# Line passes of a four-stage convolution kernel: products in four column groups of 32 with one signal per line, identity product in one matmul of 128

## The chip, the cores and the metric

The kernel runs on the 8 NeuronCores of one Trainium2 chip. Each core works on 4 of the 32 images, with the same program and no exchange between cores. The metric is device time in microseconds (us) of the slowest core, as the median of several runs.

A core has a matrix engine (TensorE, PE in the profile; its weight loads are PEld), a vector engine (DVE), a scalar engine (ACT), GpSimd (POOL) and a queue for transfers (SP). They run on their own and wait for one another by semaphores.

## The reference, cut to what matters

Four layers, each added to its input after a normalisation. The change is in the last, four recurrences over lines of the image: down, up, right, left. `x` has shape (32, 32, 56, 56): image, channel, row, column.

```python
def conv1d(x, w, b):                      # 9 taps over the line, 32 -> 32 channels
    return conv_general_dilated(x, w, padding=[(4, 4)]) + b[None, :, None]

def _scan_fwd(slices, w, b):
    def step(carry, s):
        new = s + relu(conv1d(carry, w, b))
        return (new, new)
    _, out = scan(step, slices[0], slices[1:])
    return concatenate([slices[:1], out])

def _scan_bwd(slices, w, b):
    seg = flip(slices[1:-1])
    _, out = scan(step, slices[-1], seg)
    return concatenate([slices[:1], flip(out), slices[-1:]])

rows = _scan_bwd(_scan_fwd(rows_of(x), w_d, b_d), w_u, b_u)
cols = _scan_bwd(_scan_fwd(cols_of(rows), w_r, b_r), w_l, b_l)
```

Each new line needs the line before it, finished. The recurrence is serial, 55 + 54 + 55 + 54 = 218 lines in all.

## The kernel before

The program has a long first part (layers 1 to 3, mixed, until about 940 us of the span) and `part_spatial`, which ends layer 3 and does layer 4.

**Layout.** A line has 56 positions. They lie in 4 quarters (Q = 4) on the partitions, 32 channels each (C = 32), so all 128 partitions are in use, and 14 positions by 4 images are the 56 float32 values of a line per partition (STEP = 56, B = 4). ROWS_T holds all lines for the two passes over rows, COLS_T those for the two over columns. The text calls the four passes first to fourth; in the code they are p = 0 to 3 of `PASSES`.

**One line.** Line n is accumulated in one of two PSUM banks, CV[n % 2]:

1. `put_slice` (matmuls at L1794) puts the line itself plus the bias into the bank, as a product with the identity `eye`. ACT has written that sum to BIASED well ahead (`add_bias`, L1882). It needs no earlier line, so PE issues it for line k + 1 right behind the products of line k.
2. The products (L1833) add the convolution of the line before: three `band`s, for the quarter's own positions (56 columns of signal) and for the neighbours to either side (52 columns). The weights `wr` of a band are 128 x 128; they are used in two halves of 64 columns (m0 = 0 and 64), which write partitions 0 to 63 and 64 to 127 of the bank.
3. DVE (L1983) takes the larger of the bank and the line's own value, which is the line plus the relu, and writes it back in place. It waits for `s_cv`, PE for the next line's products waits for `s_line`.

After the products and the next identity product PE issues one filler matmul (`keep_warm`, L1782), bfloat16 with 128 weight columns and 448 columns of signal (WARM_WIDTHS), whose result nobody reads. So the order on PE is fixed by the code: products of line k, identity product of line k + 1, filler, products of line k + 1, and so on.

**Around the passes.** Behind the second pass ROWS_T is turned into COLS_T, behind the fourth COLS_T into OUT, in four groups of lines (TURN_GROUPS); ACT does a group of 16 pieces (L1897, L1909) as soon as its lines are done, the third group 7 lines ahead of the pass's end, and half of the last group's pieces after the last line, DVE the other half. Then the sum with X3BC and the store.

```python
n = BASE[p] + k
if n > 1:
    pe.wait_ge(s_line, n - 1)
```

Of the kernel before, what the change touches and what calls it, by code (L numbers as in the profile page):

```python
# [27 lines left out]
BATCH, C, H, W = 32, 32, 56, 56  # L28
B = BATCH // CORES
HW = H * W  # L30
P = 128
# [17 lines left out]
Q = 4  # L49
# [1221 lines left out]
STEP = QB * B  # L1271
# [364 lines left out]
KR = 9  # L1636
BANDS = Q + KR - 1
LINES = H
HALF_M = P // 2

TURN_GROUPS = ((10, 14), (6, 10), (2, 6), (0, 2))

# [7 lines left out]
def part_spatial(nc, I, X2, R, bank, fixed, projection, depthwise, out):  # L1650
# [6 lines left out]
    with ExitStack() as ctx:  # L1657
# [3 lines left out]
        wr = M.sb("wr", [P, 4, BANDS * C])  # L1661
        rb = M.sb("rb", [P, 4])
        BIASED = M.sb("BIASED", [P, 2, HW])
        eye = M.sb("eye", [P, P])
# [18 lines left out]
        VA, CV, IDLE = bank[4], bank[5:7], bank[7]  # L1683
# [18 lines left out]
        s_cv = M.sem("line_conv_done")  # L1702
# [17 lines left out]
        def quarter(k):  # L1720
            return slice(C * k, C * (k + 1))
# [8 lines left out]
        def turn_piece(i, j, group):  # L1730
            lo, hi = group
            src = ROWS_T[quarter(j), :].rearrange("p (hb i wb b) -> p i hb wb b", i=Q, wb=QB, b=B)[:, i, lo:hi]
            to = COLS_T[quarter(i), :].rearrange("p (wb j hb b) -> p j hb wb b", j=Q, hb=QB, b=B)[:, j, lo:hi]
            return to, src
# [14 lines left out]
        with nc.Block() as block:  # L1749
            @block.sync  # L1750
            def _(sp):
                for t, name in later_loads:
                    sp.dma_start(t[:, :], I[name]).then_inc(s_ld, 16)
                sp.wait_ge(s_zero, 1)
                for p in range(4):
                    for j in range(Q):
                        sp.dma_start(wr[quarter(j), p, j * C:(j + KR) * C], I["wr"][p]).then_inc(s_ld, 16)

                sp.wait_ge(s_sum, len(TURN_GROUPS))
                sp.dma_start(outg, OUT[:, :]).then_inc(s_st, 16)  # L1760
                sp.wait_ge(s_st, 16)
# [15 lines left out]
            @block.tensor  # L1777
            def _(pe):
                def keep_warm(n, width=512):

                    for _ in range(n):
                        nc.tensor.matmul(IDLE[:, 0:width], warm[:, 0:P], warm[:, 0:width], start=True, stop=True)  # L1782

                def put_slice(p, k):

                    if p == 2 and k == 1:
                        keep_warm(12)
                        pe.wait_ge(s_turn, len(PIECES) * (len(TURN_GROUPS) - 1) + HALF_PIECES)
                        pe.wait_ge(s_turn2, HALF_PIECES)
                    at = (PASSES[p][1] + k * PASSES[p][2]) * STEP  # L1790
                    n = BASE[p] + k
                    pe.wait_ge(s_pre, n)
                    for m0 in range(0, P, HALF_M):
                        nc.tensor.matmul(CV[n % 2][m0:m0 + HALF_M, 0:STEP], eye[:, m0:m0 + HALF_M],  # L1794
                                         BIASED[:, p % 2, at:at + STEP], start=True, stop=False)

                def average(n, step):

                    if step == 0:
                        pe.wait_ge(s_aggr, B * (n + 1))  # L1800
                    else:
                        pe.wait_ge(s_step, 3 * (n + 1))
                    for j in range(Q):
                        nc.tensor.matmul(VA[quarter(j), B * step:B * (step + 1)], eyeq[:, :],  # L1804
                                         var[:, n, :] if step else mv[:, n, :, 0], start=True, stop=True).then_inc(s_avg, 1)

                average(0, 0)
                depthwise.tensor_rows(pe, D_REST[0], 1, 4)
                average(0, 1)
                depthwise.tensor_rows(pe, D_REST[0], 2, 4)  # L1810
                depthwise.tensor_rows(pe, D_REST[0], 3, 4)
                depthwise.tensor_rows(pe, D_REST[1], 0, 1)

                pe.wait_ge(s_zero, 2)
                keep_warm(WARM_X3)
                average(1, 0)
                average(1, 1)
                keep_warm(WARM_ROWS)

                pe.wait_ge(s_ld, 16 * n_later)  # L1820
                pe.wait_ge(s_rows, B)
                put_slice(0, 1)
                for p, (buf, first, way, steps) in enumerate(PASSES):
                    for k in range(1, steps + 1):
# [3 lines that stand above are left out]
                        at = (first + (k - 1) * way) * STEP  # L1828
                        for band, lo, hi in ((0, 0, QB), (-1, 1, QB), (1, 0, QB - 1)):

                            for m0 in range(0, P, HALF_M):
                                w = wr[:, p, (Q - Q * band) * C + m0:(Q - Q * band) * C + m0 + HALF_M]
                                ins = nc.tensor.matmul(CV[n % 2][m0:m0 + HALF_M, lo * B:hi * B], w,  # L1833
                                                       buf[:, at + (lo + band) * B:at + (hi + band) * B],
                                                       start=False, stop=(band == 1))
                                if band == 1:
                                    ins.then_inc(s_cv, 1)
                        if k < steps:
                            put_slice(p, k + 1)
                        elif p < 3:  # L1840
                            put_slice(p + 1, 1)
                        for width in WARM_WIDTHS:
                            keep_warm(1, width)
# [68 lines left out]
            def _(v):  # L1912
# [63 lines left out]
                for p, (buf, first, way, steps) in enumerate(PASSES):  # L1976
                    for k in range(1, steps + 1):
                        at = (first + k * way) * STEP
                        row = buf[:, at:at + STEP]
                        n = BASE[p] + k  # L1980
                        v.wait_ge(s_cv, P // HALF_M * n)

                        nc.vector.tensor_tensor(row, CV[n % 2][:, 0:STEP], row, ALU.max).then_inc(s_line, 1)  # L1983
                    if p == 1:
                        v.wait_ge(s_line, BASE[2])
                        for i, j in PIECES[:HALF_PIECES]:
                            to, src = turn_piece(i, j, TURN_GROUPS[-1])
                            nc.vector.tensor_copy(to, src).then_inc(s_turn2, 1)
# [143 lines left out]
```

## Time and profile before

| | |
|---|---|
| median of 3 runs | 1190.58 us (1189.02 to 1191.71) |
| the profiled execution | 1191.45 us |
| its span, slowest core (core 4) | 1189.7 us |
| spans of the 8 cores | 1180.8 to 1189.7 us |
| PE busy | 838.3 us, 70% of the span, 6726 records |
| PE weight loads busy | 354.5 us, 30% |
| DVE busy | 853.6 us, 72% |
| ACT, POOL busy | 775.6 us (65%), 719.0 us (60%) |

Times of the trace are microseconds from the span's start; a span is from a core's first instruction to its last. A float32 matmul of the program shows as two matmul records and two load records. In a row, "128*64 128x56 f32" is a weight of 128 rows by 64 columns, and a signal of 128 partitions by 56 columns. The end of a matmul is modelled from its start and length. "Idle before, releaser" names what ended an engine's wait, by the semaphore that came last. The granted clock is given as a share of 2.4 GHz: 1.00 is that level, 0.50 is 1.2 GHz.

### The profile page before, as it was taken

How to read it: one execution, taken by the hardware profiler on the slowest of the kernel's cores; microseconds unless marked ns; L12 is line 12 of the kernel's file. 1: busy time of each engine (PE TensorE's matmuls, PEld its weight loads, DVE VectorE, ACT ScalarE, POOL GpSimd, SP SyncE). 2: the span in 40 equal slices, each digit the busy share in tenths (PEclk: the TensorE clock that was granted, in tenths of full speed). 3: DMA queues.
4: the chain of work that ended last, by engine and by line, in shares of the span. 5: the costliest groups of instructions: out<-in, count | busy, mean ns of one | idle time of the engine just before them, and what ended most of it. 6: DMA issues, size and time to landing. Idle time of an engine off the chain costs nothing. (4 is left out here: it accounts for less than half of the span.)

```text
span 1189.7 us, 19234 instructions; the slowest of 8 cores (1180.8 to 1189.7 us)
## 1 busy us (share of the span) xinstructions
PE 838.3 (70%) x6726; PEld 354.5 (30%) x6733; DVE 853.6 (72%) x941; ACT 775.6 (65%) x1710; POOL 719.0 (60%) x466
## 2 busy tenths in 40 slices
PE   0998646656557666766766676566467889999995
PEld 0443211211112112211221221122112347776773
DVE  4253159899999999999999999999999562222222
ACT  1256668777776777787678678777765239646176
POOL 5100149999998898899889888988998400000001
PEclk9999758888777788888888888887778989999998
DMA  6800186766876666667666676776666000000001
GB/s 149 168 1 1 49 182 152 170 154 155 186 169 150 161 153 154 155 158 174 156 156 160 152 157 141 166 174 156 155 156 128 19 5 3 3 2 2 2 3 55
DMA packets 45300, 136.60 MB, mean 115 GB/s; under 512 B 12728, under 2 KB 18738, under 8 KB 44946
## 3 DMA queue, kind: packets, MB, share of 16 engines
q1 hardware_dynamic: 45202, 135.36, 50.2%
q8 instruction: 53, 0.87, 0.3%
q14 instruction: 45, 0.37, 0.1%
HBM read 107.81 MB, written 16.11 MB: 104 GB/s over the span
## 5 line engine op out<-in xcount | busy, mean ns | idle before, releaser
L703 POOL TENSOR_TENSOR a_arena<-a_arena 128x896 f32<-128x896 f32 x223 | 433.9, 1958 | 70.5 <-PE k_bank L861 32.9
L1157 DVE TENSOR_TENSOR_SCAN a_arena<-k_pair,a_arena 128x898 f32<-128x898 f32 x224 | 447.3, 2012 | 8.2 <-ACT k_pair L1038 7.8
L1038 ACT ACTIVATE k_pair<-a_arena,a_a_neg 128x448 f32<-128x448 f32 x448 | 264.8, 623 | 95.1 <-DVE a_arena L1157 88.4
L847 PE MATMUL k_bank<-a_B,a_sel 96*128 96x448 bf16 x224 | 95.4, 426 | 232.0 <-DVE a_arena L1143 174.0
L1143 DVE TENSOR_TENSOR a_arena<-k_bank,a_arena 128x896 f32<-128x896 f32 x140 | 150.9, 1078 | 44.4 <-PE k_bank L847 26.0
L1220 POOL TENSOR_TENSOR a_arena<-a_BS,a_arena 128x896 f32<-128x896 f32 x84 | 151.9, 1808 | 15.1 <-ACT a_BS L1012 6.7
L1775 POOL TENSOR_TENSOR d_OUT<-d_OUT,d_X3BC 128x896 f32<-128x896 f32 x3 | 6.3, 2084 | 221.0 <-ACT d_OUT L1909 221.0
L861 PE MATMUL k_bank<-a_arena,k_ksel 128*32 128x448 f32 x896 | 129.2, 658 | 1.6 <-DVE a_arena L703 1.6
L847 PEld LDWEIGHTS k_bank<-a_B,a_sel 96*128 96x128 bf16 x224 | 23.5, 105 | 321.0 <-DVE a_arena L1143 207.6
L1782 PE MATMUL k_bank<-d_warm 128*128 128x448 bf16 (+1 forms) x263 | 91.4, 375 | 0.3 <-issue 0.2
L247 PE MATMUL k_bank<-a_arena 96*128 96x448 f32 x168 | 69.4, 569 | 31.2 <-DMA a_arena<-a_arena 31.2
L1455 PE MATMUL k_bank<-k_X,k_w_d 64*64 64x208 f32 (+7 forms) x414 | 86.6, 386 | 0.0
L312 ACT ACTIVATE k_X<-a_XH 32x112 f32<-32x112 f32 x112 | 45.2, 404 | 57.1 <-DVE a_XH L357 54.5
L1983 DVE TENSOR_TENSOR d_ROWS_T<-k_pair,d_ROWS_T 128x56 f32<-128x56 f32 x109 | 23.6, 217 | 77.2 <-PE k_pair L1833 77.2
L1983 DVE TENSOR_TENSOR d_COLS_T<-k_pair,d_COLS_T 128x56 f32<-128x56 f32 x109 | 23.6, 217 | 76.8 <-PE k_pair L1833 76.8
L1012 ACT ACTIVATE a_BS<-k_bank 128x448 f32<-128x448 f32 x84 | 45.2, 539 | 47.5 <-PE k_bank L847 47.5
L1794 PE MATMUL k_pair<-d_BIASED,d_eye 128*64 128x56 f32 x872 | 63.4, 224 | 1.2 <-ACT d_BIASED L1882 1.2
L1833 PE MATMUL k_pair<-d_COLS_T,d_wr 128*64 128x52 f32 (+1 forms) x1308 | 60.9, 228 | 0.0
L1833 PE MATMUL k_pair<-d_ROWS_T,d_wr 128*64 128x52 f32 (+1 forms) x1308 | 60.9, 228 | 0.0
L797 PE MATMUL k_bank<-a_arena,a_w_dtp 128*128 128x448 f32 x56 | 51.8, 1028 | 6.4 <-DVE a_arena L1109 6.4
L352 DVE TENSOR_TENSOR a_arena<-k_bank,a_arena 128x448 f32<-128x448 f32 x28 | 17.4, 624 | 53.4 <-PE k_bank L247 53.4
L852 PE MATMUL k_bank<-a_arena,a_diag_d 128*128 128x448 f32 x56 | 29.1, 602 | 37.4 <-ACT k_XM L1002 37.4
(195 smaller groups left out, 1466.9 us busy)
## 6 DMA issues: line engine op xcount, KB each, us to landing
a_arena<-dd_scratch SPq DMA_DIRECT2D x112, 448.0 KB, 8.3
a_arena<-c_scratch SPq DMA_DIRECT2D x224, 224.0 KB, 5.9
dd_scratch<-a_arena SPq DMA_DIRECT2D x28, 448.0 KB, 2.5
a_arena<-a_XH SPq DMA_DIRECT2D x112, 56.0 KB, 8.1
a_arena<-a_arena SPq DMA_DIRECT2D x12, 232.0 KB, 12.1
a_arena<-a_arena SPq DMA_DIRECT2D x12, 174.0 KB, 15.1
a_arena<-cw_scratch SPq DMA_DIRECT2D x4, 392.0 KB, 8.0
c_scratch<-a_CR SPq DMA_DIRECT2D x28, 56.0 KB, 7.9
```

The costliest lines, as they stand in the source:

```text
L247: ins = nc.tensor.matmul(CV[u % 3][:, 0:CHW], wconv[:, kw, :], stv[:, i, c * ROWS:(c + 1) * ROWS, kw:kw + W], start=(kw == 0), stop=(kw == 2))
L703: eng.tensor_tensor(HC[:, gu % 4, :, :], HS[:, gu % UNITS_M, :, 1:], CS[:, g % C_SLOTS, gu % HALF_UNITS, :].unsqueeze(1).to_broadcast([P, ...
L847: nc.tensor.matmul(BK[:, 0:T], sel[:, u, :], B3[:, k % 2, :], start=True, stop=True).then_inc(s_bsp, 1)
L861: ins = nc.tensor.matmul(Y[C * q:C * (q + 1), 0:T], ssum[:, :], HC[:, gu % 4, q % DG, :], start=False, stop=(pair % NG == NG - 1))
L1038: ins = nc.scalar.activation(decays(gu, dg), DDB[:, k % 2, br * DG + dg, 0, :], ACT.Exp, scale=a_neg[:, a:a + 1])
L1143: nc.vector.tensor_tensor(DB[:, gu % DB_SLOTS, :, 1:], BK[:, 0:T].unsqueeze(1).to_broadcast([P, DG, T]), DDB[:, k % 2, br * DG:(br + 1) * ...
L1157: nc.vector.tensor_tensor_scan(h, pairs[gu % 2][:, DA_AT:DA_AT + DG * T1], b, 0.0, ALU.mult, ALU.add).then_inc(s_scan, 1)
L1220: nc.gpsimd.tensor_tensor(DB[:, gu % DB_SLOTS, :, 1:], row.unsqueeze(1).to_broadcast([P, DG, T]), DDB[:, k % 2, br * DG:(br + 1) * DG, 1, ...
L1455: ins = nc.tensor.matmul(to[:, :, w0 * B:w1 * B], w_d[src, t, dst], rhs[:, :, (w0 + band) * B:(w1 + band) * B], start=(n == 0), stop=(n == ...
L1782: nc.tensor.matmul(IDLE[:, 0:width], warm[:, 0:P], warm[:, 0:width], start=True, stop=True)
L1794: nc.tensor.matmul(CV[n % 2][m0:m0 + HALF_M, 0:STEP], eye[:, m0:m0 + HALF_M], BIASED[:, p % 2, at:at + STEP], start=True, stop=False)
L1833: ins = nc.tensor.matmul(CV[n % 2][m0:m0 + HALF_M, lo * B:hi * B], w, buf[:, at + (lo + band) * B:at + (hi + band) * B], start=False, stop ...
```

## The change

The products of a line use the weights in four pieces of 32 columns in place of two of 64: 12 matmuls in place of 6. `s_cv` is raised once a line, by the last of the 12, in place of twice by the two of the last band, and DVE waits for n in place of 2 n. The identity product is one matmul with all 128 columns of `eye` in place of two with 64. Nothing else differs; the filler stays.

```diff
-                    for m0 in range(0, P, HALF_M):
-                        nc.tensor.matmul(CV[n % 2][m0:m0 + HALF_M, 0:STEP], eye[:, m0:m0 + HALF_M],
-                                         BIASED[:, p % 2, at:at + STEP], start=True, stop=False)
+                    nc.tensor.matmul(CV[n % 2][:, 0:STEP], eye[:, :], BIASED[:, p % 2, at:at + STEP], start=True, stop=False)
...
-                            for m0 in range(0, P, HALF_M):
-                                w = wr[:, p, (Q - Q * band) * C + m0:(Q - Q * band) * C + m0 + HALF_M]
-                                ins = nc.tensor.matmul(CV[n % 2][m0:m0 + HALF_M, lo * B:hi * B], w,
+                            for m0 in range(0, P, C):
+                                w = wr[:, p, (Q - Q * band) * C + m0:(Q - Q * band) * C + m0 + C]
+                                ins = nc.tensor.matmul(CV[n % 2][m0:m0 + C, lo * B:hi * B], w,
                                                        buf[:, at + (lo + band) * B:at + (hi + band) * B],
                                                        start=False, stop=(band == 1))
-                                if band == 1:
-                                    ins.then_inc(s_cv, 1)
+                        ins.then_inc(s_cv, 1)
...
-                        v.wait_ge(s_cv, P // HALF_M * n)
+                        v.wait_ge(s_cv, n)
```

PE's own list of instructions shows one line in each version, from the filler to the next filler, where "32x56" is a result of 32 partitions by 56 columns. Before (filler at L1782, products at L1833, identity at L1794):

```order
L1782 MATMUL k_bank<-d_warm 128x448
L1833 MATMUL k_pair<-d_ROWS_T,d_wr 64x56 x2
L1833 MATMUL k_pair<-d_ROWS_T,d_wr 64x52 x4
L1794 MATMUL k_pair<-d_BIASED,d_eye 64x56 x2
L1782 MATMUL k_bank<-d_warm 128x448
```

And changed, where the same three lines of code are L1781, L1830 and L1792:

```order
L1781 MATMUL k_bank<-d_warm 128x448
L1830 MATMUL k_pair<-d_ROWS_T,d_wr 32x56 x4
L1830 MATMUL k_pair<-d_ROWS_T,d_wr 32x52 x8
L1792 MATMUL k_pair<-d_BIASED,d_eye 128x56
L1781 MATMUL k_bank<-d_warm 128x448
```

The order is the same. Of the 9 matmuls of a line 8 had 64 weight columns and the filler 128; now 12 of 14 have 32, and the identity has the filler's 128.

## Rows read from the trace of the kernel before

**Rows 1.** Stretches: busy us (x records) of PE, PEld, DVE, ACT, POOL; clock, DMA.
```profile
975.00:1073.60 98.60, 98.44 (x1853) 70.05 (x1854) 23.64 (x110) 70.92 (x171) 0.00 (x0) 1.00 0.01 2
...
1077.40:1176.00 98.60, 98.54 (x1850) 69.95 (x1849) 23.66 (x110) 50.15 (x149) 4.17 (x2) 1.00 0.01 3
```

**Rows 2.** Line L1983: ns min/median/max, first and last start; its waits and its waiters.
```profile
L1983 DVE TENSOR_TENSOR d_ROWS_T<-k_pair,d_ROWS_T x109: 215/217/218, 975.7 to 1073.3; 128x56 f32<-128x56 f32 x109
...
  PE k_pair L1833: 154.0, 218
...
  PEld k_pair L1833: 43.3, 216
```

**Rows 3.** Waits, 975 to 1176 us: us in total, times, longest.
```profile
PE k_pair L1794 <- ACT d_BIASED L1882: 1.2, 2, 0.9
```

**Rows 4.** Timeline of one line: start, us, engine, line, form, count [idle before <-releaser].
```profile
1000.36 0.43 PEld L1833 LDWEIGHTS k_pair<-d_ROWS_T,d_wr 128*64 128x64 f32 x12 [0.20 <-DVE d_ROWS_T L1983]
1000.36 0.56 PE L1833 MATMUL k_pair<-d_ROWS_T,d_wr 128*64 128x56 f32 x12
...
1000.75 0.29 PE L1794 MATMUL k_pair<-d_BIASED,d_eye 128*64 128x56 f32 x4
1000.97 0.10 PEld L1782 LDWEIGHTS k_bank<-d_warm 128*128 128x128 bf16 x1
1000.97 0.36 PE L1782 MATMUL k_bank<-d_warm 128*128 128x448 bf16 x1
1000.99 0.22 DVE L1983 TENSOR_TENSOR d_ROWS_T<-k_pair,d_ROWS_T 128x56 f32<-128x56 f32 x1 [0.69 <-PE k_pair L1833]
1001.26 0.26 PEld L1833 LDWEIGHTS k_pair<-d_ROWS_T,d_wr 128*64 128x64 f32 x6 [0.20 <-DVE d_ROWS_T L1983]
```

**Rows 5.** Timeline at 944.2 us: four matmuls of 32 columns, then 64-column loads.
```profile
944.21 0.24 PE L1804 MATMUL k_pair<-d_mv,k_ksel 128*32 128x4 f32 x8 [1.32 <-DVE d_mv L1917]
944.38 0.19 PEld L1455 LDWEIGHTS k_bank<-k_X,k_w_d 64*64 64x64 f32 x4
```

**Rows 6.** Timeline, PE alone, 1000.35 to 1000.38 us: the first round of the products.
```profile
1000.36 0.27 PE L1833 MATMUL k_pair<-d_ROWS_T,d_wr 128*64 128x56 f32 x2
```

**Rows 7.** Timeline, PE alone, around 341.03 us: first round, then both rounds.
```profile
341.03 0.58 PE L861 MATMUL k_bank<-a_arena,k_ksel 128*32 128x448 f32 x4
...
341.03 0.96 PE L861 MATMUL k_bank<-a_arena,k_ksel 128*32 128x448 f32 x8
```

**Rows 8.** Lines L861 and L1804 in those stretches: ns min/median/max.
```profile
L861 PE MATMUL k_bank<-a_arena,k_ksel x8: 539/551/563, 341.0 to 341.4; 128*32 128x448 f32 x8
...
L1804 PE MATMUL k_pair<-d_mv,k_ksel x8: 172/183/193, 944.2 to 944.3; 128*32 128x4 f32 x8
```

**Rows 9.** Timeline, PE alone, 944.20 to 944.24 us: the first round there.
```profile
944.21 0.21 PE L1804 MATMUL k_pair<-d_mv,k_ksel 128*32 128x4 f32 x4 [1.32 <-DVE d_mv L1917]
```

**Rows 10.** Stretches around those rows; columns as in rows 1.
```profile
340.00:342.00 2.00, 2.00 (x20) 0.78 (x21) 1.97 (x3) 1.78 (x4) 1.28 (x1) 1.00 1.04 214
944.00:946.00 2.00, 1.79 (x16) 0.84 (x16) 0.68 (x5) 0.23 (x2) 1.00 (x2) 1.00 0.26 53
```

**Rows 11.** Timeline, PE alone, 308.2 us: two groups of two rounds each.
```profile
308.20 0.60 PE L832 MATMUL k_bank<-a_TEMPS,a_w_out 128*32 128x112 f32 x8
308.60 0.60 PE L832 MATMUL k_bank<-a_arena,a_skip_w 128*32 128x112 f32 x8
```

**Rows 12.** Timeline, loads alone, 340.15 to 341.06 us; L1455's signal has 56 columns.
```profile
340.19 0.30 PEld L1455 LDWEIGHTS k_bank<-k_X,k_w_d 128*128 128x128 f32 x2
340.34 0.16 PEld L847 LDWEIGHTS k_bank<-a_B,a_sel 96*128 96x128 bf16 x1
340.74 0.09 PEld L815 LDWEIGHTS k_bank<-a_B,a_minus_eye 32*32 32x32 bf16 x1 [0.23 <-issue]
```

**Rows 13.** Timeline, ACT alone, 1160 us to the end.
```profile
1169.64 13.42 ACT L1909 ACTIVATE d_OUT<-d_COLS_T 32x224 f32<-32x224 f32 x24 [4.33 <-DVE d_COLS_T L1983]
```

**Rows 14.** Line L1897, ACT's pieces of the turn: ns min/median/max, starts.
```profile
L1897 ACT ACTIVATE d_COLS_T<-d_ROWS_T x56: 292/387/390, 1038.3 to 1076.1; 32x224 f32<-32x224 f32 x48, 32x112 f32<-32x112 f32 x8
```

More of the change, by code:

```diff
@@ L1638 @@
 LINES = H
-HALF_M = P // 2
 TURN_GROUPS = ((10, 14), (6, 10), (2, 6), (0, 2))
```

## The prediction

> **What bounds the kernel now.** I read the windows first. The two long line stretches take 98.6 us each, so about 197 of 1190 us, and the granted clock is 1.00 in both, the 2.4 GHz level [rows 1]. PE is busy nearly throughout, DVE for a quarter of the time. Nothing outside these stretches is touched by the change.
>
> Then DVE's own line with its waits: DVE waited for PE at all 218 lines, and PE's product loads for DVE at 216 of them [rows 2]. So a line is a closed loop between two engines. The 109 updates of the first two passes start from 975.7 to 1073.3, which is 97.6 / 108 = **0.904 us** a line. The waits of all engines name ACT's bias only twice, at the start of a turn or pass, for 1.2 us in all [rows 3]; it runs far ahead otherwise.
>
> Then one line of it, in order of time [rows 4]. At 1000.36 the product loads start, and the product records end 0.56 later, at 1000.92. DVE starts 0.07 after that, takes 0.217 [rows 2], ends at 1001.21, and the next product load starts 0.05 later. That is the chain the waits show. But PE has its own chain. The identity records end at 1000.75 + 0.29 = 1001.04; the filler's load, which needs the other division of the array (128 weight columns and not 64), starts at 1000.97, 0.07 before that end. The filler matmul ends at 1000.97 + 0.36 = 1001.33; the next product load, with the division changed back, starts at 1001.26, again 0.07 before. The same 0.07 stands where four 32-column matmuls are followed by 64-column ones: an end at 944.45, a load at 944.38 [rows 5]. So each change of division costs PE a drain, and **PE and DVE are ready for the next line at the same moment**. The profile names DVE as the releaser, yet PE has no slack: whatever is added between the last product and the next line's first load lengthens every line.
>
> **The products.** A float32 matmul leaves two records, one after the other on its columns, and matmuls on different column groups run side by side. Before, 6 matmuls of 64 columns make 6 rounds of two records; after, 12 matmuls of 32 columns make 6 rounds of four. So the rounds stay six, and what changes is the length of one. Now: 0.56 in all less 0.27 for the first round leaves 0.29 for five, 0.058 each [rows 4, 6]. Rows with four column groups of 32 exist. With 448 columns of signal the first round takes 0.58 and the second ends at 0.96, so 0.38 a round; the first record alone takes 0.563, so the four tiles lie 0.02 apart [rows 7, 8]. With 4 columns of signal eight records are done in 0.24 and four in 0.21, which is 0.03 a round, and the first record takes 0.193 [rows 5, 8, 9]. Both stand at a clock of 1.00 [rows 10]. From the two, a column of signal costs (0.563 - 0.193) / 444 = 0.83 ns, and 448 of them 0.373; the 0.38 leaves under 0.01 of overhead a round, and I take 0.003.
>
> A round of 56 columns is then 0.050 and of 52 columns 0.046, above the 0.03 that a round takes with next to no signal. The products take 0.193 + 52 x 0.00083 = 0.236 for the first record, 0.050 + 4 x 0.046 for five more rounds, 0.02 for the tiles: **0.49**, against 0.56. The bounds of this term: five rounds at 0.03 give 0.41, which the streaming excludes; five at today's 0.058 give 0.546; five at the rate of the one slow four-tile stream, 112 columns in 0.20 [rows 11], give 0.73. That stream reads every fourth element of its signal and the line products read neighbours, as the 448-column rows do, so I stay with those.
>
> **The identity product.** Now it has the products' division: four records, two rounds, no drain. After, it is one matmul of 128 columns between products of 32, so the drain that today stands ahead of the filler moves ahead of the identity, and its two records run one after the other, each behind a load of 128 columns. The trace has this very sequence once: after matmuls of 64 columns, a float32 matmul of 128 columns over 56 columns of signal, then a bfloat16 one over 448 columns, which has the filler's shape, then a matmul of 32 columns [rows 12]. From the first load, at 340.19, to the load of the next division, at 340.74, it is **0.55**, and that load waited for no semaphore but started by itself. Today the same stretch, from the identity's first matmul to the next product load, is 1001.26 - 1000.75 = 0.51, of which the first record starts while products still stream.
>
> **The sum of a line.** Identity load 0.07 before the products' end: 0.49 - 0.07 = 0.42 after the first product load. Plus 0.55: the next product load at **0.97**, against 0.904, so 0.066 more. DVE would be ready at 0.49 + 0.07 + 0.217 + 0.05 = 0.83 and now waits 0.14; its gain is worth nothing. PE is late next, at every line.
>
> The one signal per line in place of two: I cost it at nothing, because DVE has that 0.14. ACT's bias stays hidden as it is now [rows 3]. The filler keeps its place and its length; now it lies wholly on the path.
>
> Of the 218 lines not all count. The last 7 of pass 4 are hidden: ACT starts its third group of output pieces at 1169.64 and works without a pause to 1183.06 [rows 13], longer than 7 lines take. At the end of pass 2 the same group takes 16 x 0.387 = 6.2 us [rows 14], as long as 7 lines of 0.904, so longer lines there are seen. That leaves 211 lines: 211 x 0.066 = **13.9 us**. The profiled execution took 1191.45 us (span 1189.7); with 13.9 it is 1205.4. The median of the three runs lies 0.87 below it, so the forecast is **1204.5**.
>
> **Rivals.**
> A, *DVE keeps the loop, and the line gets shorter.* If the 128-column load did not wait for the drain, or the filler did not hold up the next products, the period would be DVE's 0.83: 0.074 less for 204 lines (the last 7 of pass 2 would then wait for ACT as well), 15.1 us, **1175.5**. It decides at 0.484 us from the identity's load to the next product load (0.904 - 0.42); beneath it the kernel gains. For it speaks that the profile names DVE as what PE waits for. Against it: the row with 0.55, and the drain at every change of division I looked at. 5%.
> B, *no change*: the two ends meet by chance near 0.904, so within 2.4 us. It needs 0.06 us of the identity and filler to vanish. 5%.
> C, *the rounds stay at 0.058*, because four loads a round cost what two long ones did. Products 0.546, period 1.026, 0.122 x 211 = 25.7 us: **1216.3**. The eight records of 4 columns, 0.03 a round, speak against it. 12%.
> D, *the records are issued no faster than now*: 12 records over five rounds of 0.058 are 0.029 per record after the first, and 24 would need 0.236 + 23 x 0.029 = 0.90; period 1.38, some 100 us: **1292**. No row shows 24 such records in a line, so it can't be ruled out; but eight records in 0.24, 0.19 of which is the first one, leave 0.007 each. With the slow stream's rounds the same idea gives 0.73, period 1.21 and 64 us: 1255. 4% for both.
> The Trainium skill has a rule on this side, in "TensorE: Matmul & The Clock Gate", section "Wait — 56ns, not 53.3ns?": start-to-start of matmuls never drops below about 25 ns, however small. By it the products would take 0.236 + 23 x 0.025 = 0.81 and the period would be 1.29, an estimate from that figure of about 1272 us. Today's 0.029 a record agrees with it; the eight records at 0.007 each don't, so it has no chance beyond D's.
>
> **How the numbers follow.** The forecast as summed, with the uncertain hundredths of its three terms (0.01 each, and up to 0.035 of round overhead), covers a line longer by 0.03 to 0.11: 1197 to 1214, 70%. C lies just above; A, B and D outside; 4% lies between B and the forecast. The range is 1197 to 1217 and holds some 82%. A measurement of this kernel can tell about 0.2%, or 2.4 us, from no change. Faster by more: A, 5%. Within: 5%. Slower by more: 90%.
>
> **What would show it.** DVE's updates 0.97 apart; 24 product records in 0.49 and not 0.56; the identity's load of 128 columns 0.07 before their end; 0.55 from there to the next product load; that load no longer released by DVE but starting some 0.19 after DVE's end; line stretches of about 105.5 us; a clock still at 1.00. Wrong is the forecast if the load of 128 columns starts while products stream, if a product load starts before the filler is done (A), or if rounds of four tiles take 0.058 or more (C, D).

## The result and the profile after

The changed kernel takes **1204.12 us** (median of 4 runs, 1203.72 to 1207.43), the kernel before, beside it, 1191.14 (1189.02 to 1195.14): a ratio of 1.0118, 95% interval 1.0092 to 1.0144. It is 13.0 us slower (11 to 17 by the interval); the forecast was 13.9 us over the profiled execution of before. In some executions of several kernels, the one before among them, the cores of one die show a lower granted clock and the time is longer: medians and ranges count these, the ratios and their intervals leave them out. The profiled execution of the changed kernel has a span of 1205.6 us on its slowest core, core 5; all rows of after are from that core.

DVE's line (L1983 before, now L1979), with what it waited for and who waited for it; durations are ns min/median/max, then the first and last start in us. It answers to [rows 2]:

```profile
L1979 DVE TENSOR_TENSOR d_ROWS_T<-k_pair,d_ROWS_T x109: 216/217/218, 979.3 to 1083.6; 128x56 f32<-128x56 f32 x109
L1979 DVE TENSOR_TENSOR d_COLS_T<-k_pair,d_COLS_T x109: 216/216/217, 1088.0 to 1192.4; 128x56 f32<-128x56 f32 x109
...
  PE k_pair L1830: 167.3, 218
...
  PEld k_pair L1830: 49.9, 216
```

The 109 updates of the first two passes lie (1083.6 - 979.3) / 108 = **0.966 us** apart, against 0.904 [rows 2], and the same in the last two. So a line is longer by 0.0627 (0.9663 less 0.9036, each the mean of a core's 216 distances; core 4 of before alone has 0.9042), and 13.0 / 0.0627 = 207 lines of it make the whole difference. The update itself is as long as it was; DVE's wait for PE has grown from 154.0 to 167.3 us, by 13.3.

One line of the changed kernel follows in order of time (start, us, engine, line, form, count, idle before and releaser); it answers to [rows 4]:

```profile
1010.56 0.35 PEld L1830 LDWEIGHTS k_pair<-d_ROWS_T,d_wr 128*32 128x32 f32 x24 [0.23 <-DVE d_ROWS_T L1979]
1010.56 0.49 PE L1830 MATMUL k_pair<-d_ROWS_T,d_wr 128*32 128x56 f32 x24
1010.98 0.30 PEld L1792 LDWEIGHTS k_pair<-d_BIASED,d_eye 128*128 128x128 f32 x2
1010.98 0.43 PE L1792 MATMUL k_pair<-d_BIASED,d_eye 128*128 128x56 f32 x2
1011.12 0.22 DVE L1979 TENSOR_TENSOR d_ROWS_T<-k_pair,d_ROWS_T 128x56 f32<-128x56 f32 x1 [0.75 <-PE k_pair L1830]
1011.14 0.16 PEld L1781 LDWEIGHTS k_bank<-d_warm 128*128 128x128 bf16 x1
1011.25 0.35 PE L1781 MATMUL k_bank<-d_warm 128*128 128x448 bf16 x1
1011.53 0.35 PEld L1830 LDWEIGHTS k_pair<-d_ROWS_T,d_wr 128*32 128x32 f32 x24 [0.23 <-DVE d_ROWS_T L1979]
1011.53 0.49 PE L1830 MATMUL k_pair<-d_ROWS_T,d_wr 128*32 128x56 f32 x24
```

The reader is to follow PE down this list. The 24 product records take 0.49 and end at 1011.05. The identity's load of 128 columns starts at 1010.98, 0.42 after the first product load and 0.07 before that end. From there to the next product load it is 1011.53 - 1010.98 = 0.55. DVE is done at 1011.12 + 0.217 = 1011.34, 0.19 before that load: PE comes late, not DVE. Yet the row still names DVE as the load's releaser. DVE's semaphore is the one the load waits for, so its name stands there although it had come 0.19 earlier; the name alone would mislead.

Two waits of after, from 975 to 1194 us (us in total, times, longest), the first of which answers to [rows 3]:

```profile
PE k_pair L1792 <- ACT d_BIASED L1878: 1.5, 2, 0.9
PEld k_pair L1830 <- issue: 0.2, 1, 0.2
```

ACT's bias is as far ahead as it was. The stretches that answer to [rows 1] (busy us and records of PE, PEld, DVE, ACT, POOL; granted clock; DMA share; GB/s):

```profile
978.50:1084.00 105.50, 105.50 (x2945) 72.45 (x2945) 23.80 (x110) 71.05 (x172) 0.00 (x0) 1.00 0.02 4
1087.30:1193.00 105.70, 105.30 (x2942) 72.18 (x2941) 23.89 (x111) 51.00 (x150) 4.18 (x2) 1.00 0.02 4
```

The stretches have 2,945 matmul records in place of 1,853, and the clock is 1.00, as before. ACT's third group of output pieces hides the last lines, as in [rows 13]:

```profile
1185.85 13.44 ACT L1905 ACTIVATE d_OUT<-d_COLS_T 32x224 f32<-32x224 f32 x24 [5.36 <-DVE d_COLS_T L1979]
```

### The profile page after: what moved, and what is told of

Its sections match the earlier page's. It is cut to its first block and busy times, and to the rows that moved or that the text cites. A ratio compares the mean times of both kernels' runs of the same rounds, so it can differ in the third digit from the quotient of the medians.

```text
span 1205.6 us, 23601 instructions; the slowest of 8 cores (1192.8 to 1205.6 us)
## 1 busy us (share of the span) xinstructions
PE 859.9 (71%) x8913; PEld 361.4 (30%) x8913; DVE 850.9 (71%) x941; ACT 775.2 (64%) x1710; POOL 719.4 (60%) x466
## 5 line engine op out<-in xcount | busy, mean ns | idle before, releaser
L861 PE MATMUL k_bank<-a_arena,k_ksel 128*32 128x448 f32 x896 | 131.5, 668 | 2.4 <-DVE a_arena L703 1.6
L1792 PE MATMUL k_pair<-d_BIASED,d_eye 128*128 128x56 f32 x436 | 93.3, 296 | 1.5 <-ACT d_BIASED L1878 1.5
L1781 PE MATMUL k_bank<-d_warm 128*128 128x448 bf16 (+1 forms) x266 | 89.1, 364 | 0.0
L1455 PE MATMUL k_bank<-k_X,k_w_d 64*64 64x208 f32 (+7 forms) x414 | 86.3, 385 | 0.0
L1979 DVE TENSOR_TENSOR d_ROWS_T<-k_pair,d_ROWS_T 128x56 f32<-128x56 f32 x109 | 23.7, 217 | 84.0 <-PE k_pair L1830 84.0
L1979 DVE TENSOR_TENSOR d_COLS_T<-k_pair,d_COLS_T 128x56 f32<-128x56 f32 x109 | 23.5, 216 | 83.3 <-PE k_pair L1830 83.3
L1792 PEld LDWEIGHTS k_pair<-d_BIASED,d_eye 128*128 128x128 f32 x436 | 64.8, 188 | 17.9 <-issue 1.3
L1455 PEld LDWEIGHTS k_bank<-k_X,k_w_d 64*64 64x64 f32 (+1 forms) x414 | 37.5, 154 | 55.5 <-issue 52.1
```

The source lines that it names most:

```text
L861: ins = nc.tensor.matmul(Y[C * q:C * (q + 1), 0:T], ssum[:, :], HC[:, gu % 4, q % DG, :], start=False, stop=(pair % NG == NG - 1))
L1455: ins = nc.tensor.matmul(to[:, :, w0 * B:w1 * B], w_d[src, t, dst], rhs[:, :, (w0 + band) * B:(w1 + band) * B], start=(n == 0), stop=(n == ...
L1792: nc.tensor.matmul(CV[n % 2][:, 0:STEP], eye[:, :], BIASED[:, p % 2, at:at + STEP], start=True, stop=False)
```

## The experiments

A time per line is the distance of DVE's starts; where a core or a count is named, it is taken from all 216 distances of a core, and a line is called longer if it is so by 0.05 or more.

| run | us, median (range) | ratio to before, 95% interval | a line, us |
|---|---|---|---|
| e1_identity32 | 1199.86 (1199.15 to 1202.25) | 1.0079, 1.0052 to 1.0106 | 0.828, but 53 or 54 of 216 longer |
| e2_identity128_products64 | 1220.47 (1215.67 to 1239.84) | 1.0238, 1.0181 to 1.0295 | 1.036 |
| e3_after_filler256 | 1187.1 (1184.97 to 1193.21) | 0.9972, 0.9951 to 0.9992 | 0.886 |
| e4_before_filler512 | 1197.58 (1195.83 to 1199.34) | 1.0064, 1.0046 to 1.0083 | 0.930 |
| e5_before_filler384 | 1193.85 (1186.66 to 1198.28) | 1.0022, 1.0003 to 1.0041 | 0.903 |
| e6_identity32_four_signals | 1201.58 (1197.01 to 1230.92) | 1.0061, 1.0034 to 1.0088 | 0.904, but 24 to 36 longer |
| e7_identity32_no_filler | 1207.25 (1199.39 to 1224.93) | 1.012, 1.0076 to 1.0163 | 0.828 or 1.10, by the clock |
| e8_after_filler128 | 1234.54 (1230.38 to 1238.49) | 1.0351, 1.0303 to 1.04 | 0.833, then 1.406 on seven cores |
| e9_after_no_filler | 1221.92 (1220.38 to 1224.23) | 1.025, 1.0206 to 1.0294 | 0.828, then 1.300 |
| e10_after_four_signals | 1205.4 (1201.51 to 1208.01) | 1.0108, 1.0076 to 1.014 | 0.966 |
| e11_after_filler192 | 1181.21 (1179.25 to 1182.91) | 0.9888, 0.984 to 0.9937 | 0.860 |
| e12_filler128_448_ahead_of_turn | 1180.06 (1176.52 to 1181.16) | 0.9878, 0.9836 to 0.992 | 0.833, but 29 of 0.966 |

### The two halves of the change apart

**e2**: the kernel before with the identity alone in one matmul of 128; products in halves of 64, two signals.

```diff
-                    for m0 in range(0, P, HALF_M):
-                        nc.tensor.matmul(CV[n % 2][m0:m0 + HALF_M, 0:STEP], eye[:, m0:m0 + HALF_M],
-                                         BIASED[:, p % 2, at:at + STEP], start=True, stop=False)
+                    nc.tensor.matmul(CV[n % 2][:, 0:STEP], eye[:, :], BIASED[:, p % 2, at:at + STEP], start=True, stop=False)
```

> The kernel before with only the identity product in one matmul of 128 columns; products in two pieces of 64 as before. Theory: products end at 0.56, the identity's load at 0.49, the next product load 0.55 later, at 1.04 in place of 0.904: 0.136 more for 211 lines, 28.7 us slower than before, about 1220 us. Rival (the loss of the change comes from the four pieces, the identity is neutral): 1191 us.

A line is 1.036. Its timeline (columns as above) on core 4:

```profile
1000.44 0.56 PE L1831 MATMUL k_pair<-d_ROWS_T,d_wr 128*64 128x56 f32 x12
1000.93 0.30 PEld L1793 LDWEIGHTS k_pair<-d_BIASED,d_eye 128*128 128x128 f32 x2
...
1001.20 0.35 PE L1782 MATMUL k_bank<-d_warm 128*128 128x448 bf16 x1
1001.48 0.43 PEld L1831 LDWEIGHTS k_pair<-d_ROWS_T,d_wr 128*64 128x64 f32 x12 [0.23 <-DVE d_ROWS_T L1981]
```

The identity's load again starts 0.07 before the products' end (1001.00), and again the next product load is 0.55 behind it. So the identity in one piece costs 1.036 - 0.904 = **+0.132** a line, and the products in pieces of 32 give back 1.036 - 0.966 = **0.070**. The difference, 0.062, is the change. The division changes twice a line here as it did before (then ahead of the filler and behind it, now ahead of the identity and behind the filler), so the price is not one more drain but its place. Before, the identity's records began while products still streamed, and the filler started 0.05 behind the products' end [rows 4]; here the filler starts 0.20 behind it (1001.20), in the changed kernel too. How much of the 0.15 is the drain and how much the identity's two records one behind the other was not measured apart.

**e1**: the other half alone, the changed kernel with the identity in four pieces of 32, so that only the filler needs another division.

```diff
-                    nc.tensor.matmul(CV[n % 2][:, 0:STEP], eye[:, :], BIASED[:, p % 2, at:at + STEP], start=True, stop=False)
+                    for m0 in range(0, P, C):
+                        nc.tensor.matmul(CV[n % 2][m0:m0 + C, 0:STEP], eye[:, m0:m0 + C],
+                                         BIASED[:, p % 2, at:at + STEP], start=True, stop=False)
```

> The change with its identity product in four matmuls of 32 columns, the products' own division. Theory (a line lasts as long as the longer of two chains, PE's and DVE's, and PE drains at each change of division): the products end at 0.49, two more rounds of 0.046 and 0.05 end the identity at 0.586, the filler's load stands 0.07 ahead of that, 0.516, and the next product load at 0.516 + 0.36 - 0.07 = 0.81. DVE's chain is 0.83, so DVE sets the line: 0.83 in place of 0.904, 0.07 less for 204 lines, some 14.5 us under the kernel before: 1176 to 1178 us. The product load is again released by DVE. Rival (four pieces cost by themselves, whatever the identity does): no gain on the kernel before, 1191 to 1204 us.

Missed, by 22 us. Three lines in four are the 0.83 that rival A gave to DVE's loop; every fourth has a hole. The timeline on core 6:

```profile
1005.58 0.22 DVE L1981 TENSOR_TENSOR d_ROWS_T<-k_pair,d_ROWS_T 128x56 f32<-128x56 f32 x1 [0.61 <-PE k_pair L1832]
...
1006.41 0.22 DVE L1981 TENSOR_TENSOR d_ROWS_T<-k_pair,d_ROWS_T 128x56 f32<-128x56 f32 x1 [0.61 <-PE k_pair L1832]
1007.39 0.10 PEld L1781 LDWEIGHTS k_bank<-d_warm 128*128 128x128 bf16 x1 [1.10 <-issue]
...
1007.68 0.35 PEld L1832 LDWEIGHTS k_pair<-d_ROWS_T,d_wr 128*32 128x32 f32 x24 [0.20 <-issue]
...
1008.24 0.22 DVE L1981 TENSOR_TENSOR d_ROWS_T<-k_pair,d_ROWS_T 128x56 f32<-128x56 f32 x1 [1.62 <-PE k_pair L1832]
```

1006.41 - 5.58 is a line of 0.83; the next is 1.83, because PE's filler load stands still for 1.10 with nothing to wait for ("issue"). Counted in the trace, these holes come every 256 records of PE, loads among them. What arrives meanwhile is seen in the view of transfers of that core, from 1000 to 1012 us in 40 slices of 0.3 us (GB/s, then the queue's packets, MB and share):

```profile
GB/s 0 0 55 0 0 0 0 0 0 0 0 0 0 0 0 55 0 0 0 0 0 0 0 0 0 0 0 0 55 0 0 0 0 0 0 0 0 0 0 0
...
q8 instruction: 3, 0.05, 2.2%
```

Three packets of instructions, 0.05 MB in all, 16 KB each, 13 slices or 3.9 us apart. A block of 16,384 bytes is 256 instructions of 64 bytes. e1 has 24 + 24 records of products, 8 + 8 of the identity and 1 + 1 of the filler, 66 a line, so a block lasts 256 / 66 = 3.9 lines, and at 0.828 would have to come every 3.2 us. PE resumes at 1007.39, 2.9 us behind the fetch in the slice at 1004.5, and the next fetch, in the slice at 1008.4, starts 1.0 to 1.3 us after that: PE is **short of instructions**. On each core the lines' mean is 0.927 to 0.968, or 3.6 to 3.8 us a block. The changed kernel has 54 records a line, 4.7 lines or 4.6 us a block, and no hole; before it was 34.

The Trainium skill, in "Runtime: NRT & Kernel Launch", section "Instruction fetch mechanics", has the instructions refilled in 16 KiB blocks of 256, which these rows agree with. It also has the fetch hidden because issue is slower than the fill; in e1 every fourth line, longer by up to 1.2 us, differs from that, and the measurement decides.

**e7**: e1 without the filler, 64 records a line, so exactly 4 lines a block.

```diff
-WARM_WIDTHS = (448,)
+WARM_WIDTHS = ()
```

> The change with the identity in four pieces of 32 and no filler matmul in the lines; nothing else of PE's work is left out, the filler has no result. Theory by the chains alone: no change of division is left in a line, PE is ready at 0.52, DVE sets 0.83, the same time as with the filler, 1176 to 1178 us, if the granted clock stays at 1.00. Rival (the filler holds the clock): the clock falls to 0.50 in the line passes; the product rounds then double from 0.046 to 0.09 and the line grows by about 0.3, 218 x 0.3 = 65 us: about 1240 us.

Where the clock is 1.00 it is again 0.828 with every fourth line longer (0.97, 1.25 or 1.5), which is what the block of 256 asks for. But the clock does not hold, on core 2 from the first pass on (columns as in the stretches above):

```profile
990.00:1015.00 25.00, 19.06 (x812) 14.06 (x800) 5.58 (x26) 24.80 (x57) 0.00 (x0) 0.77 0.02 4
1015.00:1040.00 25.00, 21.54 (x736) 16.84 (x736) 4.83 (x23) 13.46 (x8) 0.00 (x0) 0.50 0.02 4
...
1115.00:1140.00 25.00, 15.95 (x848) 12.11 (x851) 5.64 (x26) 5.71 (x25) 0.00 (x0) 1.00 0.02 4
```

At 0.50, the 1.2 GHz level, a line takes 1.10. The cores' spans differ by 39 us (1184.2 to 1222.9) with how long each stayed there. In each of the three other runs, too, a core has a mean clock of 0.80 to 0.82, where the cores of the profiled execution of before have 0.85 or 0.86. Both forecasts of the time missed, as the clock fell on some cores only and for a while. The time says little; the holes' spacing is what this run is for.

### Signals

**e10**: the changed kernel with all four matmuls of the last band signalling, DVE waiting for 4 n. **e6**: the same edit on e1.

```diff
-                        ins.then_inc(s_cv, 1)
+                                if band == 1:
+                                    ins.then_inc(s_cv, 1)
...
-                        v.wait_ge(s_cv, n)
+                        v.wait_ge(s_cv, P // C * n)
```

> The change with a signal from each of the four matmuls of the last band, DVE waiting for 4 n. In the kernel with the identity in four pieces this lengthened the undisturbed lines from 0.828 to 0.904. Theory (here PE's chain sets the line and DVE has 0.14 to spare, so the number of signals is worth nothing): lines stay 0.966, the time within 2.4 us of the change, 1204 us. Rival (the signals hold up PE itself, so they count here too): 0.076 more for 211 lines, 16 us, 1220 us.

> The first of these kernels (identity in four pieces) with a signal from each of the four matmuls of the last band, DVE waiting for 4 n. There DVE's chain sets the line, so a cost of signals would show in full. Theory (the signals come with the records, 0.007 apart, and cost nothing): same line of 0.83, same time within 2.4 us of the kernel with one signal. Rival, the rule of the Trainium skill in TensorE: Matmul & The Clock Gate, section The cost: per-tile semaphore tail (26.3 ns for each signal): three more signals are an estimated 0.079 a line, 16 us more, about 1193 us.

In e10 a line stays at 0.966 (core 2; columns as in the rows of DVE's line above):

```profile
L1980 DVE TENSOR_TENSOR d_ROWS_T<-k_pair,d_ROWS_T x109: 215/215/217, 974.5 to 1078.8; 128x56 f32<-128x56 f32 x109
```

DVE starts 0.15 behind the products' end here (1002.43 against 1002.28) in place of 0.07, but PE is later still. Signals are worth nothing where PE's chain sets the line. In e6, where DVE's does, they are not free. Core 3:

```profile
1001.35 0.49 PE L1832 MATMUL k_pair<-d_ROWS_T,d_wr 128*32 128x56 f32 x24
...
1001.99 0.22 DVE L1982 TENSOR_TENSOR d_ROWS_T<-k_pair,d_ROWS_T 128x56 f32<-128x56 f32 x1 [0.69 <-PE k_pair L1832]
```

DVE starts 0.15 behind the products' end (1001.84), not 0.07, and idles 0.69 a line in place of e1's 0.61. Lines without a hole are 0.904 against 0.828, so three more signals cost 0.076, or 25 ns each. The change from two signals to one is worth none of this: DVE starts 0.07 behind the products' end with two [rows 4] as with one. The Trainium skill's "TensorE: Matmul & The Clock Gate", section "The cost: per-tile semaphore tail", puts 26.3 ns on each signal; these rows agree. The time is nevertheless close to e1's: with longer lines a block lasts 3.9 x 0.904 = 3.5 us, so less is missing, and only 24 to 36 lines have a hole. The means, 0.934 to 0.956, again make 3.6 to 3.7 us a block, so both are paced by the instructions. The theory missed the line; the rival had the line right but not the time, as even the lowest run, 1197.01, lies above its 1193.

### Whether PE had slack before

**e4** and **e5**: the kernel before with a filler of 512 and of 384 columns.

```diff
-WARM_WIDTHS = (448,)
+WARM_WIDTHS = (512,)
```

> The kernel before with the filler lengthened from 448 to 512 columns of signal. Theory (PE had no slack: both chains ended together at 0.904): 64 columns at 0.41 ns are 0.026, lines of 0.93, 5.5 us slower, about 1196.5 us, and the product loads start some 0.08 after DVE's end in place of 0.05. Rival (DVE alone set the line and PE had slack): no change, 1191 us.

> The kernel before with the filler shortened to 384 columns. Theory: PE is ready 0.026 earlier, DVE's chain still takes 0.904: no change within 2.4 us of 1191. Rival (PE's drain alone set the line, and DVE's 0.05 is read into it): lines of 0.878, 5.5 us faster, 1185.5 us.

DVE's line in e4 (core 3) first, then in e5 (core 1):

```profile
L1983 DVE TENSOR_TENSOR d_ROWS_T<-k_pair,d_ROWS_T x109: 216/217/219, 975.1 to 1075.5; 128x56 f32<-128x56 f32 x109
```

```profile
L1983 DVE TENSOR_TENSOR d_ROWS_T<-k_pair,d_ROWS_T x109: 216/217/218, 980.0 to 1077.5; 128x56 f32<-128x56 f32 x109
```

100.4 / 108 = 0.930 and 97.5 / 108 = 0.903. Sixty-four columns more lengthen every line by 0.026, the whole of their price; sixty-four fewer change nothing, as DVE's chain then holds the line. Both chains did end together. e5's time is 0.2% above that of before, 0.5 us more than the forecast allowed, with an interval that just excludes no change. Its lines are no longer; they begin later in the profiled execution, at 980.0 where those of before begin at 975.7 [rows 2], so what is there stands ahead of the lines, in a part that e5 leaves alone, and its cause stays open.

### The filler on the path

In the changed kernel the filler lies wholly on PE's chain, so a shorter one should give time back, down to DVE's 0.83. **e3**, **e11**, **e8**, **e9** have 256, 192, 128 columns and none.

```diff
-WARM_WIDTHS = (448,)
+WARM_WIDTHS = (256,)
```

> The change with the filler cut from 448 to 256 columns of signal. Theory (the filler now lies wholly on PE's chain, which sets the line): 192 columns of bfloat16 at 0.41 ns are 0.08, so 0.89 a line in place of 0.97, 16.5 us under the change: about 1187 us, some 0.3% under the kernel before. Rival (the filler is hidden as it was meant to be): 1204 us as the change. If the shorter filler lets the granted clock fall in the line passes, well above 1204.

> The change (products in four pieces, identity in one of 128) with the filler cut from 448 to 128 columns. The filler of 256 gave lines of 0.886; by the same 0.41 ns a column 128 more off are 0.052: PE ready at 0.834, DVE's chain 0.83. Theory of two chains alone: lines of 0.835, 0.07 under before for 204 lines, 14 us: about 1177 us. Second theory, from the long lines of the kernel with the identity in four pieces (PE stops at every 256th record until a block of 16384 bytes of instructions has come, and blocks came every 3.6 to 4.0 us at best): 54 records a line are 4.74 lines a block, 3.96 us at 0.835, just enough, so few or no long lines; if the limit is nearer 4.0, every fifth line is longer by 0.1 or so and the time is about 1180 us. Rival (four pieces cannot go under the kernel before): 1187 us or more.

> The change without the filler in the lines. The chains: PE is ready at 0.42 + 0.36 = 0.78, DVE at 0.83: lines of 0.83, and 52 records a line are 4.9 lines a block, 4.09 us, so no long lines: about 1176 us if the granted clock stays at 1.00. Rival (without the filler the clock falls for stretches, as in the kernel with the identity in four pieces and no filler, whose clock fell to between 0.61 and 0.83 on five cores): lines over 1.0 in stretches, 1195 us or more.

> The change with the filler at 192 columns, between the 256 that kept the clock and the 128 that lost it. PE's chain sets the line, and 192 columns fewer took 0.080 us off it, so 64 more take 0.027: lines of 0.860, and 0.904 - 0.860 = 0.044 less than before over some 206 lines, 9 us, about 1182 us, if the granted clock stays at 1.00 through the turn. The rival: it falls to 0.50 at the start of the third pass, as with 128 columns, the lines of the last two passes take about 1.4 and the time is about 1230.

192 columns fewer take 0.080 off a line (0.966 to 0.886), 64 more 0.026 (0.860), 64 more 0.027 (0.833): 0.41 or 0.42 ns a column throughout, and e9's 0.828 is DVE's floor, as in e1. So the shares of the line are as the theory has them. With 256 and 192 the time follows, 0.28% and 1.1% under before. With 128 and with none it does not, and here e8's and e9's forecasts from the line alone missed; e9's rival, the falling clock, came out. Stretches of e8, core 0 and then core 2:

```profile
1050.00:1075.00 25.00, 23.45 (x578) 17.47 (x567) 6.21 (x29) 19.70 (x73) 0.00 (x0) 0.82 0.02 4
1075.00:1100.00 25.00, 25.00 (x486) 19.55 (x486) 3.88 (x18) 1.71 (x8) 0.00 (x0) 0.50 0.01 3
```

```profile
1075.00:1100.00 25.00, 25.00 (x812) 19.93 (x810) 6.47 (x30) 5.40 (x24) 0.00 (x0) 1.00 0.02 4
```

The clock goes to 0.50 just behind the turn between the second and the third pass, and 18 lines fit where core 2, which kept it, has 30. What PE did ahead of it, on core 0 (PE alone):

```profile
1059.73 0.49 PE L1830 MATMUL k_pair<-d_ROWS_T,d_wr 128*32 128x56 f32 x24
1060.38 2.54 PE L1781 MATMUL k_bank<-d_warm 128*128 128x512 bf16 x11 [0.16 <-issue]
1064.32 0.40 PE L1792 MATMUL k_pair<-d_BIASED,d_eye 128*128 128x56 f32 x2 [1.40 <-ACT d_BIASED L1878]
```

These are the last line of the pass, a row of fillers, and a pause of 1.40 for ACT, which turns the image and then writes the bias. The pause is 1.4 on all eight cores, core 2 too, and 1.4 to 1.5 in e9, where all eight cores fell; it is 0.6 to 0.7 in the changed kernel, 1.0 to 1.1 in e3 and 1.2 to 1.3 in e11, where none fell. A shorter line brings PE to the turn earlier against ACT, so the filler's length sets the pause as well as how many columns of filler the lines ahead of it hold.

**e12**: 128 columns everywhere but in the last 30 lines of the second pass.

```diff
-                            keep_warm(1, width)
+                            keep_warm(1, 448 if p == 1 and k > steps - 30 else width)
```

> The change with a filler of 128 columns everywhere but in the last 30 lines of the second pass, which have 448. If what PE does just ahead of its pause at the start of the third pass decides whether the clock falls there, it stays at 1.00: 30 lines of 0.966 and the others of 0.834, so 30 x 0.062 - 181 x 0.070 = -10.8 us against the kernel before, about 1180 us. The rival, that sparse lines behind the pause let it fall, or that the short filler can't hold it anywhere: 0.50 from the third pass on, lines of 1.4, about 1230 us.

The turn, the stretch behind it, and DVE's line of the last two passes, all core 0:

```profile
1069.20 0.40 PE L1792 MATMUL k_pair<-d_BIASED,d_eye 128*128 128x56 f32 x2 [0.65 <-ACT d_BIASED L1878]
```

```profile
1075.00:1100.00 25.00, 25.00 (x829) 19.94 (x818) 6.48 (x30) 6.60 (x29) 0.00 (x0) 1.00 0.02 5
```

```profile
L1979 DVE TENSOR_TENSOR d_COLS_T<-k_pair,d_COLS_T x109: 215/216/218, 1070.3 to 1160.5; 128x56 f32<-128x56 f32 x109
```

The clock holds on all cores, and the last two passes run at 90.2 / 108 = 0.835 with a filler of 128 (0.833 but for two lines, of 1.016 and 0.864). So the short filler is able to hold it in the lines; it was the turn that lost it. **1180.06 us** is 1.2% under before and 2.0% under the changed kernel, the best version found, beside e11's 1181.21, from which its interval does not tell it apart. Whether the shorter pause or the longer fillers ahead of it keep the clock is open, since e12 changed both.

## Why the prediction was right, and where not

- *PE has no slack, and both chains end together.* Shown by e4, with e5 on the other side.
- *Products 0.49.* Measured 0.49, and e2 against the changed kernel gives the 0.07. Rival C's rounds of 0.058 would have given 0.55, rival D's 0.90 and the slow stream's 0.73. The Trainium skill's 25 ns from start to start ("TensorE: Matmul & The Clock Gate", section "Wait — 56ns, not 53.3ns?") would have needed 0.81; 24 records within 0.49 differ from it.
- *Identity at 0.42, 0.55 from there.* Both measured in the changed kernel; e2, where the identity stands alone, has the load 0.07 before the products' end and the 0.55 again. The one sequence of that kind in the trace of before [rows 12] carried over to 216 lines.
- *The signals at nothing.* True of this change, as e10 shows: DVE had the forecast 0.14 to spare, the 0.19 from its end to the load less the 0.05 that stood there before [rows 4]. It is not true of signals as such: e6 puts 25 ns on each as soon as DVE's chain is the longer.
- *The size.* A line grew by 0.063 in place of 0.066, as the terms were read to hundredths, and the 13.0 us are 207 such lines and not 211. That is 0.9 us too much in the sum; the run of before beside it, 1191.14 where the forecast stood on 1190.58, gives 0.6 of it back. That the total came within 0.4 us is therefore in part luck.
- *The last lines of pass 2.* They were counted as seen, and this step missed: the turn takes back what they add. Before, the third pass's first update (the first start in the row below) comes 4.73 us after the second's last, 1073.3 [rows 2]; after, 4.35 (1083.6 to 1088.0). The 0.38 is what six lines add, and PE's pause for ACT there went from 0.92 to 0.65. The last 7 lines of pass 4 are hidden as forecast: from the last update to the end it is 13.7 before and 13.3 after (medians of the cores), so 0.43 is given back, seven lines' worth. That leaves 205 of 218 lines, or 12.9 us, which the measured 13.0 agrees with.

```profile
L1983 DVE TENSOR_TENSOR d_COLS_T<-k_pair,d_COLS_T x109: 216/217/218, 1078.1 to 1175.7; 128x56 f32<-128x56 f32 x109
```

- *Missed:* "that load no longer released by DVE". It starts 0.19 after DVE's end, as said, but the row goes on naming DVE.
- *Rival A* had the right floor, 0.83, but the identity's drain stands between. With that drain moved behind the identity (e1) three lines in four reached it, but not the time, for a cause that no part of the prediction looked at, the supply of instructions; a shorter filler brought the lines to 0.833 (e12).

## What to carry to other kernels

When two engines end a loop together, walk both chains in the timeline: the releaser's name tells which semaphore a load waits for, not which engine came last. A matmul whose column division differs from that of the matmuls ahead of it was not started beside them in these traces, its load stood 0.07 before their end; so a piece that leaves the division as it is can be worth more than fewer instructions: in e2 half as many identity matmuls cost 0.132 a line, with no more changes of division than before. Before splitting matmuls further, count records per block of 256 and the time for it, and before shortening a filler look at where PE pauses, as the clock may be lost there and not where the filler is.

## What the runs showed of the hardware

- PE's instructions come in blocks of 256. At 4.6 us a block (the changed kernel) no line was longer than the others; at 3.95 (e12: 54 records in 0.833) one or two lines were, on four cores of eight, by up to 0.18; where 3.2 to 3.5 us were asked for (e1, e6, e7) PE stood still and got 3.6 to 3.8.
- Three more signals of matmuls that end together set DVE off 0.08 later (0.15 behind the products' end in e6 and e10, 0.07 in the changed kernel), some 25 ns each.
- Four tiles of 32 columns side by side, with 52 or 56 columns of signal, take 24 records in 0.49 us.
- The granted clock fell from 1.00 to 0.50 at a pause of 1.4 us behind lines with a short or no filler on seven cores of eight (e8) and on eight (e9), and held at pauses of up to 1.3 behind longer ones (e11); at 0.50 a line took 1.30 to 1.41.
